# A four-layer graph network on one core: normalization statistics on GpSimd with a power, and a rewritten dense back stage

### Which function is being tuned?

```python
def _layernorm(x, axis=-1, eps=1e-05):
    m = jnp.mean(x, axis=axis, keepdims=True)
    v = jnp.var(x, axis=axis, keepdims=True)
    return (x - m) / jnp.sqrt(v + eps)
...
    x = _layernorm(x + _L0_gnn_ref(x, edge_index, ...))         # two GCN convolutions
    x = _layernorm(x + _L1_gnn_ref(x, edge_index, ...))         # GINE, two products
    x = _layernorm(x + _L2_gnn_ref(x, edge_index, ...))         # attention, batch norm, relu
    x = _layernorm(x + _L3_gnn_ref(x, edge_index, ...))
...
    # inside _L3_gnn_ref
    h = jnp.concatenate([h, max_diff], axis=-1) @ W_upd_w + W_upd_b
    h = h @ W_out_w + W_out_b
    x = layer_norm(x + h, ln1_g, ln1_b)
    f = jax.nn.gelu(x @ ffn1_w + ffn1_b, approximate=False) @ ffn2_w + ffn2_b
    return layer_norm(x + f, ln2_g, ln2_b)
```

### What was edited?

The statistics chain moves to GpSimd in every stage, with nine operations instead of some twenty; the Newton rounds become one tensor power of -0.5. The dense back stage becomes a function of its own: the sums and products over whole tiles that GpSimd did there go to VectorE, the biases of two products go into PSUM by an extra bf16 product with a matrix of ones (each bias row split into three bf16 parts), the first layer normalization is applied from PSUM by VectorE with only its scale (its mean is taken out of the weights beforehand), and two accumulators get two banks instead of one. The preparation at the start gets some small operations more. Cut to its core:

```diff
+def biased_product_nm(pe, out, ones, bias_rows, pairs):
+
+    every_tile = bias_rows[:, :].rearrange("p (a d) -> p a d", a=1).to_broadcast([P, TILES, P])
+    pe.matmul(as_tiles(out), ones[:, :], every_tile, start=True, stop=False)
+    for j in range(TILES):
+        for n, (operand, matrix) in enumerate(pairs):
+            last = pe.matmul(tile(out, j), tile(operand, j), matrix, start=False,
+                             stop=(j == TILES - 1 and n == len(pairs) - 1))
+    return last
+
+
+def split_rows(ve, link, out, row, rest, piece):
+
+    link(ve.memset(out[:, :], 0.0))
+    for k in range(3):
+        source = row if k == 0 else rest
+        link(ve.tensor_copy(piece[0:1, :], source[0:1, :]))
+        link(ve.tensor_copy(out[32 * k:32 * k + 1, :], source[0:1, :]))
+        if k < 2:
+            link(ve.tensor_tensor(rest[0:1, :], source[0:1, :], piece[0:1, :], ALU.subtract))
+
...
-
-
 
 
...
-    def take(self, ve, step, which, buf, chain):
+    def take(self, ve, step, which, buf):
+        chains = min(step.i, self.last + 1) if isinstance(step.i, int) else step.i
+        if not isinstance(chains, int) or chains > 0:
+            ve.wait_ge(self.sem, chains * NORM_LINKS)
         for j in range(TILES):
             last = ve.bn_stats(self.stats[step.offset % 2][:, which * TILES + j, :], tile(buf, j))
-            if j < TILES - 1:
-                next(chain, None)
...
-    def chain(self, ve, step, measured):
+    def chain(self, pool, step, measured, applied):
...
-        mean, rstd, shift = (self.result[step.offset % 2][:, k, :] for k in range(3))
+        rstd, shift = self.result[step.offset % 2][:, 0, :], self.result[step.offset % 2][:, 1, :]
...
+            pool.wait_ge(self.sem, base)
+        pool.tensor_tensor(self.sums[:, :, :], s[:, :, 1:3], s[:, :, 4:6], ALU.add).then_inc(self.sem, 1)
+        pool.tensor_tensor(d, s[:, :, 1], s[:, :, 4], ALU.subtract).then_inc(self.sem, 1)
+        pool.wait_ge(self.sem, base + 2)
+        pool.tensor_tensor(shift, self.sums[:, :, 0], self.half[:, :], ALU.mult).then_inc(self.sem, 1)
+        pool.tensor_scalar(v, self.sums[:, :, 1], 1.0 / P, EPS, ALU.mult, ALU.add).then_inc(self.sem, 1)
+        pool.tensor_tensor(d, d, self.half[:, :], ALU.mult).then_inc(self.sem, 1)
+        pool.wait_ge(self.sem, base + 5)
+        pool.tensor_tensor(d, d, d, ALU.mult).then_inc(self.sem, 1)
+        pool.wait_ge(self.sem, base + 6)
+        pool.tensor_tensor(v, v, d, ALU.add).then_inc(self.sem, 1)
+        pool.wait_ge(self.sem, base + 7)
+        pool.tensor_tensor(rstd, v, self.half[:, :], ALU.pow).then_inc(self.sem, 1)
+        pool.wait_ge(self.sem, base + 8)
+        pool.tensor_tensor(shift, shift, rstd, ALU.mult).then_inc(self.sem, 1)
...
             @block.gpsimd
             def _(pool):
                 def step(st):
+                    norms.chain(pool, st, [(q["meas2"], st.item(MM4 + 1)), (q["meas1"], st.item(MM2 + 1))],
+                                [(q["x2_done"], st.item(NORM2 + 2)), (q["x1_done"], st.item(NORM1 + 2))])
                     if it := st.item(MM1):
...
 
                 def step(st):
-                    chain = norms.chain(ve, st, [(q["meas2"], st.item(MM4 + 1)), (q["meas1"], st.item(MM2 + 1))])
...
                         need(pool, q["src_T"], it, R)
                         src.issue(pool, it)
+                    norms.chain(pool, st, [(q["meas"], st.item(T_SUM + 1))],
+                                [(q["x1_done"], st.item(NORM + 2))])
...
             def _(pool):
                 def step(st):
+                    measured = [(q["meas1"], st.item(Y + 1)), (q["meas2"], st.item(FFN2 + 1))]
...
+                    norms.chain(pool, st, measured, applied)
                     if it := st.item(X4P):
...
+def dense_back_phase(nc, sh, dram):
+
...
+        X3P, NORM0, T_X3, Y, N1, T_N1, FFN1, FFN2, NORM2, X4P, NORM3 = range(1, 12)
+        X3K = NORM0 + R
+        LAGS = NORM3
...
+        bT, bN = s.bank("T"), s.bank("N")
+        bY, bO, bG = ([s.bank(f"{n}{k}") for k in range(2)] for n in "YOG")
...
+            @block.gpsimd
+            def _(pool):
+                def step(st):
+                    measured = [(q["meas2"], st.item(FFN2 + 1)), (q["meas1"], st.item(Y + 1)),
+                                (q["meas0"], st.item(X3P + 1)), (q["meas3"], st.item(X4P + 1))]
+                    applied = []
+                    for name, lag in (("x4_done", NORM3), ("n2_done", NORM2), ("x3_done", NORM0)):
+                        if before := st.item(lag + 2):
+                            applied.append((q[name], before))
+                            break
...
+                    norms.chain(pool, st, measured, applied)
+
...
+                    if it := st.item(FFN1):
+                        need(pe, q["tT_out"], it)
+                        for k in range(4):
+                            gelus = it.n * 4 + k - 1
+                            if not isinstance(gelus, int) or gelus > 0:
+                                pe.wait_ge(q["gelu"], gelus)
+                            pe.matmul(bG[k % 2][:, :], mat["F1" + "abcd"[k]], tT[it.slot][:, :], start=True, stop=True)\
...
+                        transpose4(pe, bN, n1[it.slot], sh.ident[:, :]).then_inc(q["n1_T"], 1)
+                    if it := st.item(Y):
+                        need(pe, q["x3T_out"], it)
+                        need(pe, q["n1_done"], it, 2)
+                        biased_product_nm(pe, bY[it.slot % 2], sh.ones_bf, sh.fold_bias_rows,
+                                          [(x3T[it.slot], sh.fold_self_c[:, :])]).then_inc(q["mmy"], 1)
+                    if it := st.item(FFN2):
+                        gelus = it.n * 4 + 4
+                        pe.wait_ge(q["gelu"], gelus)
+                        need(pe, q["t2p_done"], it, 2)
+                        biased_product_nm(pe, bO[it.slot % 2], sh.ones_bf, sh.f2_bias_rows,
+                                          [(g[k][it.slot], mat["F2" + "abcd"[k]]) for k in range(4)])\
+                            .then_inc(q["mmo"], 1)
...
+
+                def step(st):
+                    x4_item, x3_item = st.item(X4P), st.item(X3P)
+                    if it := x4_item:
+                        need(ve, q["n2_done"], it)
+                        ve.tensor_tensor(n2[it.slot][:, :], n2[it.slot][:, :], sh.ln2_g_4[:, :], ALU.mult)\
+                          .then_inc(q["u_done"], 1)
+                    if it := x3_item:
+                        need_dma(ve, xh_loaded, it)
+                        ve.tensor_tensor(as_tiles(z[it.slot]), wide(xh[it.slot], 1), as_tiles(sh.bn_scale_4), ALU.mult)\
+                          .then_inc(q["z1"], 1)
+                    if it := x4_item:
+                        need(ve, q["u_done"], it)
+                        need(ve, q["x3k_done"], it)
+                        need(ve, q["x4_done"], it, 2)
+                        ve.tensor_tensor(x4p[it.slot][:, :], n2[it.slot][:, :], x3k[it.slot][:, :], ALU.add)\
+                          .then_inc(q["x4p_done"], 1)
+                    if it := x3_item:
+                        need(ve, q["z1"], it)
+                        ve.tensor_tensor(z[it.slot][:, :], z[it.slot][:, :], sh.bn_shift_4[:, :], ALU.add)\
+                          .then_inc(q["z2"], 1)
+                    if it := x4_item:
+                        need(ve, q["x4p_done"], it)
+                        norms.take(ve, st, 3, x4p[it.slot]).then_inc(q["meas3"], 1)
+                    if it := x3_item:
+                        need(ve, q["z2"], it)
+                        need(ve, q["x3_done"], it, 2)
+                        ve.scalar_tensor_tensor(out=as_tiles(x3p[it.slot]), in0=as_tiles(z[it.slot]), scalar=0.0,
+                                                in1=wide(xh[it.slot], 0), op0=ALU.max, op1=ALU.add)\
+                          .then_inc(q["x3p_done"], 1)
+                    if it := st.item(X3K):
+                        need(ve, q["x3_done"], it)
+                        ve.tensor_tensor(x3k[it.slot][:, :], x3[it.slot][:, :], sh.ln2_b_4[:, :], ALU.add)\
+                          .then_inc(q["x3k_done"], 1)
+                    if it := x3_item:
+                        need(ve, q["x3p_done"], it)
+                        norms.take(ve, st, 0, x3p[it.slot]).then_inc(q["meas0"], 1)
+                    if it := st.item(N1):
+                        norms.ready(ve, st)
+                        need(ve, q["n1_T"], it, R)
+                        for j in range(TILES):
+                            rstd = norms.columns(st, 1, j)[0]
+                            last = ve.scalar_tensor_tensor(out=tile(n1[it.slot], j), in0=tile(bY[it.slot % 2], j),
+                                                           scalar=rstd, in1=tile(sh.ln1_g_4, j), op0=ALU.mult,
+                                                           op1=ALU.mult)
+                        last.then_inc(q["n1_done"], 1)
+                    if it := st.item(Y):
```

(66 more changed lines are left out.)

187 lines of the change are left out of this document (119 added, 68 removed).

### What did one profiled run look like?

One profiled execution on the slowest core, in us unless ns is written; L12 is line 12 of the kernel. 1 busy time (PEld: TensorE's weight loads), 2 busy tenths in 40 slices (PEclk: granted clock), 3 DMA queues, 4 the chain that ended last, 5 costly groups with the idle time before them and its releaser, 6 DMA issues. The chain is left out here.

```text
span 4529.9 us, 68089 instructions
## 1 busy us (share of the span) xinstructions
PE 2802.4 (62%) x14714; PEld 2152.2 (48%) x14714; DVE 3908.0 (86%) x13244; ACT 2118.8 (47%) x4441; POOL 2556.6 (56%) x2693
## 2 busy tenths in 40 slices
PE   0047877778768425644332776776777777627885
PEld 0035666666656324522212565555555556515664
DVE  4059999999997688848788999999999999789995
ACT  0025665656556323423231555555555555614555
POOL 1767777677742447477753555454554544355765
PEclk9999899999988657867765888888888888858988
DMA  2024444444436455422213111111111111032210
GB/s 88 1 74 138 152 145 148 149 143 152 144 129 189 134 142 147 139 79 61 63 35 109 38 56 49 49 56 49 52 52 49 56 49 51 22 100 61 67 38 23
DMA packets 310564, 393.48 MB, mean 87 GB/s; under 512 B 63491, under 2 KB 217206, under 8 KB 310033
## 3 DMA queue, kind: packets, MB, share of 16 engines
q1 hardware_dynamic: 270418, 320.82, 22.0%
q0 software_dynamic: 40000, 71.07, 6.2%
HBM read 205.16 MB, written 187.99 MB: 87 GB/s over the span
## 5 line engine op out<-in xcount | busy, mean ns | idle before, releaser
L163 PE MATMUL bk_O<-sh_mats,bk_g 128*128 128x128 f32 x3136 | 562.7, 363 | 399.9 <-DVE bk_t2p L1759 399.2
L163 PEld LDWEIGHTS bk_O<-sh_mats,bk_g 128*128 128x128 f32 x3136 | 546.3, 275 | 418.1 <-issue 416.4
L1534 POOL TENSOR_TENSOR bk_n<-bk_n,sh_ln_g 128x512 f32<-128x512 f32 x98 | 142.8, 1457 | 722.9 <-ACT bk_n L299 722.9
L299 ACT ACTIVATE bk_n<-bk_t1p,bk_norm_result 128x128 f32<-128x128 f32 x392 | 161.5, 482 | 539.9 <-DVE bk_norm_result L277 539.9
L1616 PE MATMUL bk_G<-bk_tT,sh_mats 128*128 128x512 f32 x784 | 353.4, 593 | 0.0
L690 ACT ACTIVATE fr_x2h<-fr_pre,fr_norm_result 128x128 f32<-128x128 f32 x392 | 161.5, 482 | 313.9 <-DVE fr_norm_result L277 313.9
L1664 ACT ACTIVATE bk_g<-bk_G,sh_vcols 128x512 f32<-128x512 f32 x392 | 267.6, 687 | 48.8 <-PE bk_G L1616 46.3
L155 PE MATMUL fr_D<-sh_ident,fr_x 128*128 128x128 f32 x392 | 74.4, 319 | 228.3 <-DVE fr_x L293 228.1
L217 DVE BATCH_NORM_STATS2 fr_stats<-fr_pre 128x6 f32<-128x128 f32 x784 | 215.5, 286 | 0.0
L1616 PEld LDWEIGHTS bk_G<-bk_tT,sh_mats 128*128 128x128 f32 x784 | 141.7, 191 | 141.1 <-issue 140.8
L572 POOL TENSOR_TENSOR fr_x1b<-fr_x,shf_l1b 128x512 f32<-128x512 f32 x98 | 126.1, 1287 | 137.9 <-DVE fr_x L293 137.9
(11 more groups left out here) (369 smaller groups left out, 11063.3 us busy)
## 6 DMA issues: line engine op xcount, KB each, us to landing
x2h<-fr_x2h SPq DMA_DIRECT2D x98, 512.0 KB, 3.0
bk_xh<-x2h SPq DMA_DIRECT2D x98, 512.0 KB
fr_xin<-in_x SPq DMA_DIRECT2D x98, 256.0 KB, 3.3
h<-fr_h SPq DMA_DIRECT2D x98, 256.0 KB, 3.1
x<-fr_x SPq DMA_DIRECT2D x98, 256.0 KB, 2.0
out<-bk_x SPq DMA_DIRECT2D x98, 256.0 KB, 2.1
x_ends<-fr_x_ends SPq DMA_DIRECT2D x100, 128.0 KB, 3.1
e_ends<-x_ends SPq DMA_DIRECT2D x25, 512.0 KB, 4.3
```

The source lines that it names most:

```text
L163: last = pe.matmul(tile(out, j), tile(operand, j), matrix, start=(n == 0), stop=(n == len(pairs) - 1))
L299: last = act.activation(tile(out, j), tile(in_, j), ACT.Identity, bias=shift, scale=rstd)
L1534: pool.tensor_tensor(n2[it.slot][:, :], n2[it.slot][:, :], sh.ln2_g_4[:, :], ALU.mult)\
```

### How long did it take before?

| what | before |
|---|---|
| time, median of 3 runs (range) | 4527.56 us (4525.51 to 4528.86) |
| span of the profiled execution | 4529.9 us |
| instructions | 68089 |
| busy PE / PEld | 2802.4 us (62%) / 2152.2 us (48%) |
| busy DVE | 3908.0 us (86%) |
| busy ACT | 2118.8 us (47%) |
| busy POOL | 2556.6 us (56%) |
| dense front stage, about | 400 to 1400 us of the span |
| edge stages and batch norm, about | 1400 to 2450 us |
| dense back stage, about | 2450 to 3980 us |
| edge back stage, about | 3980 to 4530 us |

### What did the forecast say?

VectorE bounds the dense back before, TensorE after; GpSimd becomes the limit in the dense front. 4527 - 370 (dense back) + 155 (front) + 5 (edge stages, preparation) = 4317 us; predicted 4315 us, between 4180 and 4460 in 8 of 10 cases.

### Did it help?

Slower: a run takes 1.4% more time than it did.

The kernel after took 4591.9 us (median of 4 runs, 4588.94 to 4592.18) against 4528.21 us before (median of 4 runs); the ratio is 1.0139, with a 95% interval of 1.0124 to 1.0153. It is 64 us slower, where 4315 us, faster, was forecast. The profiled execution's span is 4587.2 us.

The account below looks back on a forecast made before the run.

Parts of the forecast that it names:

- the edge stages and the longer preparation: Edge stages and preparation at the start: together put at plus 5 us.
- the other two terms: Dense front: about 155 us lost; dense back: about 370 us saved.
- the step grow from 10.6 to 12.2 us: Dense front: GpSimd, already close to the limit, needs 9.2 + 3 us a step, about 155 us lost.
- the chain, estimated at 3 us: Dense front: nine chained GpSimd operations at 191 ns each, plus hand-over and a slower power.
- a step of 11.7 us set by TensorE: Dense back: TensorE becomes the limit, saving 3.8 us x 98 groups; VectorE needs about 10 us a step.
- TensorE's 11.1 us: Dense back: TensorE's work per step, 287.37/400 x 15.5 us, before two short bias products are added.
- waiting for GpSimd's whole-tile additions and products: Dense back: a 128x16 VectorE operation took 1.10 us beside a GpSimd addition; six such GpSimd operations fill half the step.
- The strongest way to a slower kernel: GpSimd chain of 8 us: front step 17.2 us, 645 us more, edge stages longer, about 4850 us; slower given 0.11.

### Why was the prediction wrong?

**The main cause.** The statistics chain was put on GpSimd in every stage, and in the front and edge stages GpSimd had little or no room for it: it issues all gathers, look-ups and scatters. With the chain moved alone, and the dense back left as it was, the kernel took 5046.5 us against 4525.19 us. With the dense back alone as changed, and the chain left on VectorE in the other stages, it took 4164.93 us. In the whole change the rewritten dense back gave 423 us back in its own stage, and the other stages lost 221 + 100 + 159 = 480 us. Of the chain, the power is the dearest part: 1.67 us over 8 columns, 3.23 us over 16, 3.58 us over 20, where a multiplication took 0.20 us over 8. With only the power replaced by a multiplication of constants the kernel took 4123.77 us, 468 us less than after and 403 us less than before.

**The step that failed.** The prediction put the edge stages and the longer preparation at plus 5 us together, without adding up GpSimd's work there. The edge stages alone cost about 259 us: +100 in those ahead of the dense back and +159 in the edge back. That is nearly all of the 277 us by which the forecast of 4315 us fell short; the other two terms, 66 us too little loss in the front and 53 us too little gain in the dense back, nearly cancel. The row that was missing stood in the trace of before: in the edge back GpSimd was busy for 149.60 of 200 us, and its pauses around the indirect transfers came on top, 20.4 us before the gathers and 17.1 us before the scatters. In the middle of that stage it ran through steps of 17.3 us without a wait for another engine, so the chain of 6.2 us (2.3 us up to the power, the power's 3.58 us, and one more operation) had to lengthen the step: it became 23.2 us. In the first of the two edge stages with a normalization, in the same way, GpSimd's step went from 5.7 to 8.8 us with a chain of 2.9 us.

**The front: mechanism right, size short.** The prediction had GpSimd become the limit in the dense front and the step grow from 10.6 to 12.2 us, 155 us in all. The step came to 12.66 us from 10.55 us, 2.1 us where 1.6 us was forecast, and the stage, with its preparation, lost 221 us. The term that was too small is the chain, estimated at 3 us and measured at 3.6 us. The rest of GpSimd's step was well sized, 12.66 - 3.6 = 9.1 us against 9.2 us: the first two look-ups of a step became dearer, 1.10 and 1.40 us where they had taken 0.98 and 0.97 us, and the small copies cheaper, about 0.19 us each where most had taken 0.39 us.

**The dense back: sign and size nearly right, limit wrong.** It was forecast to save 370 us, with a step of 11.7 us set by TensorE. It saved 423 us, with a step of 10.71 us set by a ring: statistics, chain on GpSimd (6.6 us), normalization, statistics. The term that failed is TensorE's 11.1 us, taken from a stretch at a granted clock of 0.83 in which TensorE stood still ahead of each second product of the feed-forward layer. Those pauses, 4.1 us a step, are gone after the change; TensorE ran at 1.00, and its work for a step of 10.8 us fell to 345.62/400 x 10.8 = 9.3 us. That the step was not TensorE's is shown by the run with the power replaced by a multiplication: the step went on down to 9.48 us, and TensorE was then busy for 388.39 of 400 us. That the saving came so near the forecast is partly luck: the step before was read at 15.5 us, where its mean over the stage was 14.94 us, and the step after was put 1.0 us too long, so that the two errors offset each other.

**What the dense back's gain came from.** The prediction read much of VectorE's time there as waiting for GpSimd's whole-tile additions and products. That is shown: with those six cut to 8 of 512 columns in the kernel before, and the rest of that work left out, the chain still on VectorE, the step fell from 14.94 to 9.20 us and the kernel to 3952.07 us. The chain itself was cheap on VectorE: its operations took 0.15 to 0.2 us there once those operations of GpSimd did not hold them. Moved alone it saved nothing in that stage (15.29 against 14.94 us a step). The Trainium skill, page "SBUF — State Buffer", section "SBUF: two separate sides", states that GpSimd and a VectorE operation in a two-port mode or with two inputs in SBUF contend for one pair of ports, which whichever starts first holds for its whole instruction while the other blocks; the traces agree, with a 128x16 operation of VectorE at 1.10 us beside a 128x512 product of GpSimd and 151 ns without it. The block works both ways: after the change one of the chain's small GpSimd operations over 128x16 took 0.68 us in the dense back, where VectorE's sums and products over 512 columns run beside it, and 0.23 us in the run with the chain moved alone, where VectorE runs only statistics (`bn_stats`, one input) at that point.

**The other side.** The strongest way to a slower kernel was named: a costly power or a contended chain of 8 us, at 4850 us. The kind was right and the size was not needed: chains of 2.9 to 6.6 us were enough, since the edge stages lost as well.

### What carries over to other kernels?

Before work is moved to an engine, add up that engine's queue in every stage that runs the code, its pauses between indirect transfers included, and look for steps in which it waits for nobody; a share of 56% over the whole span said nothing of the stages in which it was 70 to 75% with the pauses still to be added. Where small operations look long, ask first what they stand behind: here taking the long operations of another engine away brought 573 us, and the chain that looked dear was not. A tensor power is paid by the column on GpSimd and stands in a chain of waits, so its length counts even where the engine is half idle.

### What did the runs show of the hardware?

- GpSimd's tensor power (float32) took 1.04 us over 128x4, 1.67 us over 128x8, 2.91 us over 128x16 with the chain moved alone (3.23 us in the kernel after, where VectorE works beside it) and 3.58 us over 128x20: about 0.4 us and 0.16 us for each column, an estimate from these four. A multiplication took 0.20 us over 128x8 and 0.22 us over 128x20.
- TensorE's granted clock in the dense back was 0.83 with pauses of about 4 us ahead of one product in each step, and 1.00 without them; the product of 32 instructions took 3.73 us where it had taken 5.3 to 6.2 us.
- With front instructions as before, the kernel with only the dense back changed paused 89.5 us on VectorE at the turns of its front loop in 900 us, and moved about 11 instruction packets in each 100 us of that loop, where the kernel before moved none. What brings this on was not tried.
